# Where the neighbour lists of a graph layer are keyed, finished and scattered, and who adds the residual and the mean

### What is the reference?

```
h = max(layernorm(x), 0)                               # layer 0
e = leaky_relu(f1[i] + f2[j], 0.2); e = where(adj, e, -9e15)
att = softmax(e); hp = elu(att @ (h @ W1))             # eight heads
h2 = hp @ W2; att2 = softmax(where(adj, e2, -9e15))    # output layer
x = x + (elu(att2 @ h2) + h)
h = max(layernorm(x), 0)                               # layer 1
mx = max over j with adj[i, j], j != i, of h[j];  mx = h[i] without neighbours
x = x + relu(layernorm(h @ W_self + mx @ W_neigh + b) * gamma + beta)
... layers 2 (attention, four heads) and 3 (mean over neighbours)
```

### Which lines change?

Each key tile now waits for the first of the eight maxima of the tile before, and no longer for the head loop's products. The residual sum X + Hn by GpSimd moves ahead of the keys, into the load stage. The mean of lone rows is added by VectorE in 16 operations behind step 8 of the output layer's loop. The lists are finished in two groups, tiles 0 to 13 behind step 6 and tiles 14 and 15 behind step 11; GpSimd scatters five lists between the last two keys, nine after the last key, and the last two when the second group is done.

```diff
--- before.py
+++ after.py
@@ -81,7 +81,9 @@
     SPLIT_AT = (5, 11, 12)
     ROUND_AT = (9,)
     LIST_AT = 7
-    RANK_AT, PLACE_AT, OWN_AT, COUNT_AT = 2, 5, 12, 13
+    RANK_AT, PLACE_AT, COUNT_AT = 2, 5, 13
+    OWN_AT, OWN_FIRST, OWN_BREAK, OUT_BREAK = (6, 11), 14, 14, 5
+    LONE_AT = 8
 
     LISTS_1 = range(0, LA.H)
     LISTS_2 = range(LA.H, T)
@@ -314,12 +316,12 @@
             (LA, ("spread", "r0")), (LC, ("spread", "r0", "e")),
             (LB, ("row", "rst", "rin0", "rin1", "sg", "ds", "sv", "sa")))}
         keyed = sem("keyed")
-        listed = sem("listed")
+        listing = sem("listing")
         lchain = sem("lchain")
         sorted_v = sem("sorted_v")
         ranked = sem("ranked")
         placed = sem("placed")
-        mean_in = sem("mean_in")
+        with_rows = sem("with_rows")
         out_ps = sem("out_ps")
         mean_v = sem("mean_v")
         mean_exp = sem("mean_exp")
@@ -487,32 +489,28 @@
 
             def keys(t):
 
-                pool.wait_ge(rows_cast, t + 1)
-                wait(pool, listed, t - 1)
+                wait(pool, listing, t)
                 pool.tensor_tensor(key[:, t % 2, :], A8[:, t, :], iota[:, :], ALU.mult).then_inc(keyed, 1)
 
+            normed(pool, 0, T)
+            pool.tensor_tensor(X[:, :, :], X[:, :, :], Hn[:, :, :], ALU.add).then_inc(with_rows, 1)
+
+            def list_out(tiles):
+                for t in tiles:
+                    pool.indirect_dma_start(
+                        out=lists, out_offset=bass.IndirectOffsetOnAxis(ap=place[:, t:t + 1], axis=0),
+                        in_=idx[:, t, :], in_offset=None).then_inc(lists_out, 16)
+
             pool.wait_ge(rows_cast, T)
-            for t in LISTS_1:
-                if t > 0:
-                    pool.wait_ge(S[LA]["p"], t * T)
+            for t in range(T):
                 keys(t)
-            for t in LISTS_2:
-                keys(t)
-
-
-            pool.wait_ge(S[LB]["v"], 12)
-            pool.tensor_tensor(Y, lone[:, :].rearrange("p (t o) -> p t o", o=1).broadcast_to([P, T, F]),
-                               hsum[:, 0:F].rearrange("p (o c) -> p o c", o=1).broadcast_to([P, T, F]), ALU.mult).then_inc(mean_in, 1)
-            pool.tensor_tensor(X[:, :, :], X[:, :, :], Hn[:, :, :], ALU.add).then_inc(mean_in, 1)
-            pool.wait_ge(mean_in, 2)
-            pool.tensor_tensor(X[:, :, :], X[:, :, :], Y, ALU.add).then_inc(mean_in, 1)
-
-
+                if t == OWN_BREAK:
+                    pool.wait_ge(placed, 1)
+                    list_out(range(OUT_BREAK))
             pool.wait_ge(placed, 1)
-            for t in range(T):
-                pool.indirect_dma_start(
-                    out=lists, out_offset=bass.IndirectOffsetOnAxis(ap=place[:, t:t + 1], axis=0),
-                    in_=idx[:, t, :], in_offset=None).then_inc(lists_out, 16)
+            list_out(range(OUT_BREAK, OWN_FIRST))
+            pool.wait_ge(placed, 2)
+            list_out(range(OWN_FIRST, T))
 
             def back(t):
 
@@ -903,8 +901,9 @@
                 dve.wait_ge(keyed, t + 1)
                 for k in range(SEGS):
                     ins = dve.max(cand[:, k * KEYS:(k + 1) * KEYS], key[:, t % 2, k * SEG:(k + 1) * SEG])
-                ins.then_inc(listed, 1)
-                dve.wait_ge(listed, t + 1)
+                    if k == 0:
+                        ins.then_inc(listing, 1)
+                lv(ins)
                 for k in range(0, LIST, KEYS):
                     lv(dve.max(found[:, t, k:k + KEYS], cand[:, :]))
                     if k + KEYS < LIST:
@@ -1023,21 +1022,23 @@
             f(dve.tensor_scalar(lone[:, :], deg[:, :], 0.0, None, ALU.is_equal))
             heads(LA)
 
-            def own_rows():
-
-                per_key = lambda a: a.rearrange("p (t o) -> p t o", o=1).broadcast_to([P, T, LIST])
-                lv(dve.tensor_scalar(held, found, 0.0, None, ALU.is_gt))
-                lv(dve.tensor_reduce(over[:, :], held, AX, ALU.add))
-                lv(dve.tensor_tensor(over[:, :], deg[:, :], over[:, :], ALU.is_gt))
-                lv(dve.tensor_tensor(held, found, per_key(selfidx[:, :]), ALU.not_equal))
-                lv(dve.tensor_tensor(found, found, held, ALU.mult))
-                lv(dve.tensor_reduce(rank[:, :], found, AX, ALU.max))
-                lv(dve.scalar_tensor_tensor(degree[:, :], rank[:, :], 0.0, selfidx[:, :], ALU.is_equal, ALU.mult))
-                lv(dve.tensor_tensor(rank[:, :], rank[:, :], degree[:, :], ALU.add))
-                lv(dve.scalar_tensor_tensor(held, found, 0.0, per_key(rank[:, :]), ALU.is_equal, ALU.mult))
-                lv(dve.tensor_tensor(found, found, held, ALU.add))
-                dve.tensor_copy(idx[:, :, LIST], selfidx[:, :])
-                lv(dve.tensor_copy(idx[:, :, 0:LIST], found))
+            def own_rows(g):
+
+                of = slice(0, OWN_FIRST) if g == 0 else slice(OWN_FIRST, T)
+                keys_of, held_of = found[:, of, :], held[:, of, :]
+                per_key = lambda a: a[:, of].rearrange("p (t o) -> p t o", o=1).broadcast_to([P, of.stop - of.start, LIST])
+                lv(dve.tensor_scalar(held_of, keys_of, 0.0, None, ALU.is_gt))
+                lv(dve.tensor_reduce(over[:, of], held_of, AX, ALU.add))
+                lv(dve.tensor_tensor(over[:, of], deg[:, of], over[:, of], ALU.is_gt))
+                lv(dve.tensor_tensor(held_of, keys_of, per_key(selfidx), ALU.not_equal))
+                lv(dve.tensor_tensor(keys_of, keys_of, held_of, ALU.mult))
+                lv(dve.tensor_reduce(rank[:, of], keys_of, AX, ALU.max))
+                lv(dve.scalar_tensor_tensor(degree[:, of], rank[:, of], 0.0, selfidx[:, of], ALU.is_equal, ALU.mult))
+                lv(dve.tensor_tensor(rank[:, of], rank[:, of], degree[:, of], ALU.add))
+                lv(dve.scalar_tensor_tensor(held_of, keys_of, 0.0, per_key(rank), ALU.is_equal, ALU.mult))
+                lv(dve.tensor_tensor(keys_of, keys_of, held_of, ALU.add))
+                dve.tensor_copy(idx[:, of, LIST], selfidx[:, of])
+                dve.tensor_copy(idx[:, of, 0:LIST], keys_of).then_inc(placed, 1)
 
             sv = Chain(dve, sorted_v)
             per_tile = level[:, :].rearrange("p (o l) -> p o l", o=1).broadcast_to([P, T, LEVELS])
@@ -1103,8 +1104,14 @@
                     v(dve.tensor_scalar(hsum[:, 0:F], hsum[:, 0:F], -1.0, None, ALU.add))
                 if jb == PLACE_AT:
                     places()
-                if jb == OWN_AT:
-                    own_rows()
+                if jb == LONE_AT:
+                    dve.wait_ge(with_rows, 1)
+                    for t in range(T):
+                        ins = dve.scalar_tensor_tensor(X[:, t, :], hsum[:, 0:F], lone[:, t:t + 1], X[:, t, :], ALU.mult, ALU.add)
+                    v(ins)
+                if jb in OWN_AT:
+                    own_rows(OWN_AT.index(jb))
+                if jb == OWN_AT[1]:
                     dve.tensor_scalar(over[:, :], over[:, :], short[:, 0:1], None, ALU.max).then_inc(placed, 1)
             greatest_degrees()
 
@@ -1120,7 +1127,6 @@
                 dve.wait_ge(out_ps, tiles.stop)
                 v(dve.tensor_scalar(E_out[:, tiles, :], o_out[:, tiles, :], 0.0, None, ALU.min))
             count_rounds()
-            dve.wait_ge(mean_in, 3)
             for g, tiles in enumerate(BANK_TILES):
                 dve.wait_ge(s["e"], g + 1)
                 v(dve.scalar_tensor_tensor(E_out[:, tiles, :], o_out[:, tiles, :], 0.0, E_out[:, tiles, :], ALU.max, ALU.add))
@@ -1380,7 +1386,7 @@
 
             def turn_counts():
 
-                pe.wait_ge(placed, 1)
+                pe.wait_ge(placed, 3)
                 pe.transpose(ps[0:T, 7, P:2 * P], deg[:, :], ident[:, :])
                 pe.transpose(ps[0:T, 7, 2 * P:3 * P], over[:, :], ident[:, :]).then_inc(turned_max, 1)
 
```

### What does the profiler show before the change?

How to read it: one execution, slowest core, us unless ns; L and a number is a source line. 1 busy time by engine, 2 the same in 40 slices (tenths; PEclk the granted TensorE clock), 3 DMA queues, 4 the chain that set the end, 5 groups by cost and what they waited for, 6 DMA issues and landing times.

```text
span 979.7 us, 17693 instructions; the slowest of 8 cores (948.3 to 979.7 us)
## 1 busy us (share of the span) xinstructions
PE 501.6 (51%) x7721; PEld 476.1 (49%) x7721; DVE 631.9 (65%) x1215; ACT 432.7 (44%) x381; POOL 273.0 (28%) x238
## 2 busy tenths in 40 slices
PE   1555778786877576668511000000003168877488
PEld 0444778776877576668511000000003068877477
DVE  2778899999999968999361221111101849988655
ACT  1677998988889712000040000000000349999222
POOL 3001011110112213261706777777850000000000
PEclk9787798999989879879857555555556578998789
DMA  8593011100110000000012111111120021010001
GB/s 252 178 329 112 2 45 45 45 12 35 46 44 3 2 1 1 1 1 1 9 40 58 54 54 54 54 54 51 44 76 1 0 88 42 5 45 3 1 6 39
DMA packets 20579, 47.33 MB, mean 48 GB/s; under 512 B 7041, under 2 KB 13122, under 8 KB 16914
## 3 DMA queue, kind: packets, MB, share of 16 engines
q1 hardware_dynamic: 14706, 35.14, 11.1%
q0 software_dynamic: 5792, 11.03, 4.0%
HBM read 42.70 MB, written 3.45 MB: 47 GB/s over the span
## 4 chain that ended last, share of the span: by engine, by line
DVE 31%; ACT 22%; POOL 16%; PE 13%; issue 9%; DMA 5%; another core or an unknown queue 3%; SPq 0%; DVEq 0%; ACTq 0%
ACT big L628 17%; POOL big L532 15%; DVE big L1092 5%; DVE big L930 4%; PE ps L1465 3%; PE ps L1329 3%; DVE cand L905 2%; DMA Vbuf<-in_adj 2%; ACT A L650 2%; DVE Zs L854 2%; DVE Zs L853 2%; PE ps L1331 2%; DVE stats L742 1%; POOL maxima L520 1%
## 5 line engine op out<-in xcount | busy, mean ns | idle before, releaser
L628 ACT ACTIVATE big<-Rb,q 128x2048 int8<-128x2048 f32 x164 | 312.7, 1988 | 2.3 <-PE ps L1336 1.1
L1329 PE MATMUL ps<-Vbuf,big 128*128 128x132 f16 x2432 | 255.5, 233 | 86.1 <-DVE big L930 50.1
L1329 PEld LDWEIGHTS ps<-Vbuf,big 128*128 128x128 fp8e4 x2432 | 240.3, 104 | 91.9 <-DVE big L930 43.7
L1331 PE MATMUL ps<-Vbuf,AT 128*128 128x66 f16 x2432 | 253.3, 203 | 0.0
L1331 PEld LDWEIGHTS ps<-Vbuf,AT 128*128 128x128 fp8e4 x2432 | 234.5, 103 | 0.0
L532 POOL DMA_INDIRECT big<-table,listbuf x149 | 146.9, 986 | 67.5 <-issue 39.9
L492 POOL TENSOR_TENSOR Agg<-A,iota 128x2048 f16<-128x2048 fp8e4 x16 | 64.8, 4051 | 353.3 <-DVE big L930 202.0
L930 DVE TENSOR_TENSOR big<-big,AT 128x512 int32<-128x512 int32 x192 | 148.1, 804 | 19.3 <-ACT big L628 18.1
L1149 DVE TENSOR_REDUCE xcbuf<-big 128x128 f32<-128x1280 f32 (+10 forms) x16 | 34.4, 2152 | 168.2 <-DMA big<-table,listbuf 168.2
L1434 PE MATMUL ps<-ident,Agg 128*128 128x128 f32 x16 | 3.2, 350 | 215.4 <-DVEq L1177 215.4
L704 ACT ACTIVATE Vbuf<-ps 128x512 f32<-128x512 f32 x8 | 4.7, 597 | 240.8 <-PE ps L1434 224.2
(11 more groups left out here) (239 smaller groups left out, 822.6 us busy)
## 6 DMA issues: line engine op xcount, KB each, us to landing
Rb<-rrows SPq DMA_DIRECT2D x12, 1024.0 KB, 5.4
xcbuf<-in_adj SPq DMA_DIRECT2D x8, 1024.0 KB, 11.4
Agg<-in_adj SPq DMA_DIRECT2D x4, 1024.0 KB, 10.9
Vbuf<-in_adj SPq DMA_DIRECT2D x4, 1024.0 KB, 10.4
big<-table,listbuf POOLq DMA_INDIRECT x149
table<-Hn SPq DMA_DIRECT2D x4, 256.0 KB, 2.6
out<-X SPq DMA_DIRECT2D x8, 128.0 KB, 1.8
big<-in_L_gnn_a SPq DMA_DIRECT2D x1, 256.0 KB, 3.1
```

The costliest lines, as they stand in the source:

```text
L628: act.activation(ours[n % RING].bitcast(I8), Rb[:, u, :], ACT.Sign, bias=q[:, jb, h:h + 1], scale=-1.0).then_inc(s["sg"], 1)
L1329: pe.matmul(two, mine[:, at], v[:, Gc:3 * Gc], start=jb == 0 and i % 2 == 0, stop=jb == T - 1, skip_group_check=True)
L1331: ins = pe.matmul(two[:, 0, :], A_turned[:, jb, at], v[:, 0:Gc], start=False, stop=jb == T - 1, skip_group_check=True)
```

### What were the times without the change?

| | before |
|---|---|
| median of 3 runs (lowest, highest) | 982.98 us (981.66, 988.65) |
| the profiled execution | 981.66 us |
| its span on the slowest core (core 1) | 979.7 us |
| spans of cores 0 to 7 | 964.8, 979.7, 966.1, 979.3, 954.6, 949.3, 956.2, 948.3 us |
| busy VectorE, TensorE, ScalarE, GpSimd | 65%, 51%, 44%, 28% |
| chain that ended last, by engine | VectorE 31%, ScalarE 22%, GpSimd 16%, TensorE 13% |

### What was predicted before the run?

It took ScalarE with VectorE's handoff at each head's start to bound the head loop, and VectorE to pace the output layer. 17 + 2 + 5 + 8 - 1 = 31 us, 983 - 31 = 952 us, range 938 to 966.

### What happened to the run time?

The edit saved 2.7% of the run time.

The changed kernel took 963.93 us (median of 12 runs, 958.99 to 982.01). Its time is 0.9729 of the kernel before, with a 95% interval of 0.9677 to 0.9780: 27 us less at 983 us, where the forecast had 31 us less; the time is in its range, 12 us above its 952 us. The median counts fast and slow runs, the ratio fast ones alone. The profiled execution took 960.5 us, 21.2 us less than that of the kernel before.

The account below looks back on a forecast made before the run.

Parts of the forecast that it names:

- Heads, one key at each start: First layer's head loop: each head from the second on loses 2.5 to 2.9 us, some 17 us in seven heads.
- Last two heads: First layer's head loop: about 2 us more saved at the last head, where two further keys fall.
- Output layer: Output layer's steps, where VectorE sets TensorE's pace: net about 5 us saved by removing GpSimd's sums and key contention.
- 7.5 and 5 us less and 4.6, 2 and 2 us more: Output layer: GpSimd's sums and key contention go; sixteen mean operations, own-row work in two pieces and one key are added.
- The wait behind the last product: After the output layer's last product: the slow core's 14.52 us remote wait mostly vanishes with earlier scatters, counted as 8 us.
- The load stage and the gathers' start: Residual sum in the load stage costs at most 1 us; earlier lists give nothing by themselves, as gathers await the normalised table.

### Why was the prediction right in the total, and where its terms were off?

The main cause of the gain is the moment at which GpSimd makes the key tiles (a key tile is its multiplication of 128 adjacency rows by the index, 3.85 us). Before, a key tile ran beside VectorE operations with two inputs from SBUF, which then stood still until it ended; now it runs beside VectorE's list maxima, which have one input and kept their 2.70 us. The new key rule alone, with all else as before, brought the kernel to 0.9808 of its time (0.9765 to 0.9851), the whole change to 0.9729 (0.9677 to 0.9780). The second cause is the scatters: away from the wait for the last product, they spared the slowest cores a wait on something remote, 14.52 us on core 1 for 5.92 after the change.

That contention is as the Trainium skill has it (SBUF — State Buffer, Who interferes with whom): a VectorE instruction with two SBUF inputs contends with a GpSimd instruction that reads SBUF, and the loser waits for the whole instruction. The traces agree: a mask operation (VectorE's masking of a sign tile of ScalarE) of 0.69 us took 3.50 us and ended 0.6 us after the key tile, which itself took 4.23 us for 3.85, while the maxima kept 2.70 us beside one.

- **Heads, one key at each start: forecast 2.5 to 2.9 us per head, 17 us in seven; measured 0.76 us.** This is the step that failed, by its size; seven times 2.5 to 2.9 would even be 17.5 to 20 us. The forecast took the mask's whole excess for time on the path, since ScalarE waited 3.9 us for VectorE at that place. That was the mean of 3.2 us in ordinary heads and 6.85 in the last one. And the wait ran through VectorE's drain (its copying of the finished head out of PSUM), which needs ScalarE's last tiles and TensorE's last products as well. With the contention gone VectorE waits 1.20 us more for a tile of ScalarE and 0.66 us for TensorE just ahead of the drain, so that 2.0 of the 2.8 us come back. With six keys put back to the heads' starts the period went from 30.59 to 31.35 us, not by 2.8. TensorE's clock holds back as much again: the heads of the changed kernel in which it was granted the full clock all through took 29.84 us.
- **Last two heads: forecast 2 us beyond the per-head loss; measured 4.4 and 4.4 us, that loss included.** Two key tiles in a row at the start of the last head made the drain there later by 4.4 us when put back: the second one exceeds the slack that hides most of the first. The key behind that head's list, put back alone, cost 4.4 us as well, for there TensorE has run out of tiles: the four masks took 6.19 us for 2.5, and TensorE was granted half its clock for 3.4 us soon after, which it is not on six of eight cores with the change. How the 4.4 us divide between the masks and the clock is not shown. The forecast named this contention, but priced it with 2 us. With the per-head loss the forecast had some 7 us for these two heads, against 8.8. In all the head loop gave 13.8 us on core 1 against 19 forecast: some 2 us of the first error were cancelled by the second, which was luck.
- **Output layer (a step is one masked tile of its loop of 16): forecast a net 5 us; measured 2.1 us.** The forecast's own terms, 7.5 and 5 us less and 4.6, 2 and 2 us more, add up to 3.9. Taking the keys off the steps did it: with the key rule alone the steps took 75.4 us for 80.4. The rest of the change gave 3 us back, to 78.3 us. The mean operations were forecast at 4.6 us, and they take 4.28 us when alone, but the last key tile fell right on them and made it 8.70. The forecast had this collision with 2 us, on a step; it was 4.4, nearly all on one of the sixteen, which took 4.69 us. Besides, TensorE has four steps in a row to catch up with at the end, 1.4 us more behind the last step on core 4.
- **The wait behind the last product: forecast 8 us; measured 7.6 us on core 1,** whose remote wait of 14.52 us became TensorE's own 5.92. The forecast ascribed it to the scatters because they were issued during it. With all scatters put back to that time the wait was 19.7 us on core 1 and 20.8 on core 0 in the one execution that was profiled; the other three had no room for it on these cores, and core 3 was the slowest. With the key rule alone, which leaves the scatters where they were, it was 19.1 us on core 1. With the scatters early, in six kernels, no core had it. What it is stays open. Cores 4 to 7 did not have it in the kernel before, hence they gain by the other parts nothing.
- **The load stage and the gathers' start: as forecast.** The residual sum shows in no interval, and the first gather comes no earlier for the earlier lists: the gathers begin 29.1 us after VectorE goes on behind the last product, for 28.6 before.

The sum by terms as measured on core 1 up to the first gather is 13.8 + 2.1 + 7.6 us and 0.6 of small ones, 24.1 us, against 31 forecast; behind the first gather core 1 lost 2.9 us of it again, and by the ratio the kernels' times differ by 27 us (22 to 32).

The pause of TensorE at each list, 3.4 us, is the largest idle stretch left in a head. The half clock that mostly follows is worth 0.75 us per head by the heads that went without. Whether splitting the list removes either stays open, since the one run with the list in two moved a key tile as well, had more half clock and not less, and took 32.9 us per head.

### What carries over to other kernels?

Before moving GpSimd work off a busy VectorE, ask what kind of VectorE operation it runs beside: here a key tile beside maxima, which have one input, cost the maxima nothing (2.70 us either way). Price contention by where it lies between two handoffs; 2.8 us ahead of a wait for another engine were mostly slack, but a second piece beside the first was not, and where the other engine had run out of work the contention counted in full. When spare time is given to a new consumer (here the mean operations), look for which GpSimd instruction is due at that moment.

### What was not expected of the hardware?

- The same 3.85 us key tile cost between 0 and 4.4 us of the kernel's path by its place alone: nothing that shows beside maxima, 0.76 beside one mask ahead of the drain, 4.4 beside the four masks behind a list or beside the sixteen mean operations.
- In one execution of the changed kernel a head took 29.84, 30.6 or 31.7 us according to whether TensorE was granted half its clock for 0, 3.4 or 10.2 us of it. In the kernel before, where a key tile held up a mask in each head but the first, it made no difference to its 31.35 us whether a head had none or two of these stretches of 3.4 us.
- Scatters issued by GpSimd, 0.96 us each beside maxima or an idle VectorE, took 2.27, 1.94 and 2.49 us when they began within a 2.35 us step of VectorE, and ended 0.8 us after it did; one that began together with a step kept 0.95 us. No run here puts a price on this.
- While scatters were in flight, VectorE's wait for the last product lasted up to 20.8 us instead of 5.9, on some cores only (0 to 3 before the change; 0 and 1, and less on core 3, in the profile with all scatters late), and not in every execution of one kernel. On core 1 the wait ended 4.6 us after the last scatter's start at most in three kernels; on cores 0 and 3 it also ended earlier, with scatters still to come. The profile calls it remote and shows no more.
